# Attention heads taken four at a time instead of two, in one fused layer on one core

## The chip, the cores and the metric

The kernel runs on one core of one Trainium2 chip. The metric is the time on the device in microseconds (us). Engines: TensorE (PE, with weight loads shown as PEld), VectorE (DVE), ScalarE (ACT), GpSimd (POOL) and SyncE (SP), which issues DMAs here.

## The reference, cut to what matters

Two batch rows of 512 tokens with 256 features go through an adaptive layer norm, an attention with 16 heads of width 16 and a mixture of eight experts. The change touches the attention alone:

```python
logits = einsum('bnth,bnsh->bnts', q, k)
logits = cross_head(logits, pre...)     # + rank-2 mixing of the heads, per query and per key
probs = softmax(where(causal, logits, min))
probs = cross_head(probs, post...)      # the same mixing once more
o = einsum('bnts,bnsh->bnth', probs, v)
```

`cross_head` needs, for each query and each key, weighted sums over all 16 heads. Before the softmax these sums are worked out ahead (HQ, HK); after it they have to be gathered head by head.

## The kernel before

Per batch row b the 512 tokens are four tiles of 128. Causality leaves row tile t with t + 1 key tiles, and key tile s with 4 − s row tiles. A unit is a pair of heads with one tile t; 8 pairs by 4 tiles make 32 units, and units run t = 0, 1, 2, 3, then the next pair. "Width n" below means n tiles of 128 columns.

For each head of a unit:

- **Seed and term** (ACT, L628, L630): HQ times a per-row weight, into the head's PSUM bank (seed), and a second product into SBUF (term). Width t + 1. There are four logit banks, 0 to 3.
- **Scores** (PE, L1209): a contraction over 32 rows. The two heads stand in different 32-row groups of the array.
- **Key terms** (PE, L1217): 2(t + 1) full matmuls of HK by diagonals that POOL builds (L463), then one mask matmul (L1218).
- **Logits** (DVE, L879): bank plus term to SBUF, with the row minimum. Width t + 1.
- **Exponential** (ACT, L641), in place, with the row sum. Then the reciprocal (DVE, L889) and weights on POOL (L471, L474).
- **Query sums** (DVE, L900): two scalar_tensor_tensor of width t + 1 that add into Hp, one unit later.
- **Transposes** (PE, L1229), five units later, as matmuls with a scaled diagonal; s = t of that unit, width 4 − s, into bank 4 or 5.
- **Copy** (ACT, L650) of the transposed tile to SBUF and **key sums** (DVE, L912): two scalar_tensor_tensor of width 4 − s that read the same bank and add into Hk.
- **Values** (PE, L1242), six units later, with the heads in different 32-column groups, into bank 6 or 7. When two pairs are complete, ACT copies the bank (L656), PE transposes it (L1250) and DVE reads it (**own outputs**, L921, L922).

Each engine runs one queue in program order. Per unit PE runs logits(u), transposes(u − 5), values(u − 6); ACT runs products(u + 1), transposed(u − 5), exponentials(u); DVE runs the reciprocal of u − 1, logits(u), key_sums(u − 5), query_sums(u − 1). An fp32 matmul or weight load shows as two instructions in the trace. SP fetches the rows of a pair of heads into a half of QCg and KCg (L373).

Of the kernel before, what the change touches and what calls it, by code (L numbers as in the profile page):

```python
# [11 lines left out]
P = 128  # L12
F32 = mybir.dt.float32
BF16 = mybir.dt.bfloat16
ALU = mybir.AluOpType
# [30 lines left out]
def adaln_layer(nc, x, w_qkv, w_oT, dw1, qkw, dd_w, router_w, gate_w, up_w, down_w,  # L46
# [3 lines left out]
    T = BT // B  # L50
# [20 lines left out]
    with ExitStack() as ctx:  # L71
# [33 lines left out]
        assert EARLY % 2 == 0 and EARLY // 2 <= G  # L105
# [20 lines left out]
        def spare(n):  # L126
# [25 lines left out]
        XH = [[Xf[:, 0:TRI[TI]], late4[:, R * TRK[TI]:R * TRK[TI] + TRI[TI]]], [spare(TRI[TI]), spare(TRI[TI])]]  # L152
# [4 lines left out]
        ZT = [[Xf[:, TRI[TI] + 3 * P:TRI[TI] + 6 * P], Xf[:, TRI[TI]:TRI[TI] + 3 * P]],  # L157
              [hT[:, :, :, :].rearrange("p a k t -> p (a k t)"), Y[:, 0, :]]]
        PT = sb("PT", [P, 2, T])
        PTS = [[PT[:, 0, :], PT[:, 1, :]], [spare(T), spare(T)]]  # L160
        rowmin = sb("rowmin", [P, TI, 2])
        rowsum = sb("rowsum", [P, TI, 2])
        rsum = sb("rsum", [P, TI, 2])
        w1r = sb("w1r", [P, TI, R, 2])
# [3 lines left out]
        RD_T = [[RD[:, 2 * t:2 * t + 2, :] for t in range(TI)],  # L168
                [a.rearrange("p (j c) -> p j c", j=2) for a in (
                    Y[:, 1, 0:2 * P], Y[:, 1, 2 * P:4 * P], late4[:, R * TRK[TI] + TRI[TI]:],  # L170
                    qkw_s[:, :, :].rearrange("p c m -> p (c m)"))]]
# [15 lines left out]
        OT = spare(T)  # L187
        assert cut[0] <= E * EW
# [32 lines left out]
        d_rows = [sem("d_rows0"), sem("d_rows1")]  # L221
# [23 lines left out]
        logit_mm, logit_read, prod_ready = sem("logit_mm"), sem("logit_read"), sem("prod_ready")  # L245
# [16 lines left out]
        PAIRS = N // 2  # L262
        STEPS = PAIRS * TI

        T_LAG, K_LAG, V_LAG, O_LAG = 5, 5, 6, 7
# [3 lines left out]
        def at(u):  # L269

            return u % TI, u // TI

# [71 lines left out]
        def _(sp):  # L344
# [23 lines left out]
            def load_rows(b, g, p):  # L368

                q = b * PAIRS + 2 * g + p  # L370
                after(sp, logit_read, 2 * TI * (q - 1))
                for dst, src in ((QCg, QC), (KCg, KC)):
                    sp.dma_start(dst[64 * p:64 * p + 64, :], src[64 * p:64 * p + 64, g, :]).then_inc(d_rows[p], 16)  # L373

            for b in range(B):
                sp.wait_ge(stack_act, (b + 1) * 4 * TI)
                for g in range(G):
                    for p in range(2):
                        load_rows(b, g, p)
                        e = g * 2 + p  # L380
                        if b == B - 1 and e < EARLY:
# [22 lines left out]
        def _(pool):  # L404
# [32 lines left out]
            for b in range(B):  # L437
# [48 lines left out]
                for s in range(TI):  # L486
                    diagonals(0, s)
# [963 lines left out]
```

## Time and profile before

| | |
|---|---|
| median of 3 runs | 689.08 us (683.77 to 689.19) |
| the profiled execution | 682.28 us, span 680.5 us |
| busy, PE / DVE / ACT / POOL | 603.0 / 492.1 / 340.8 / 178.3 us |
| mean granted PE clock | 0.949 of 2.4 GHz |

Busy time of PE is modelled, as matmuls are pipelined: a busy share near 100% only says that some matmul was in flight. The two head loops stand from about 101.6 to 288 us (b = 0) and from about 352 to 537 us (b = 1).

### The profile page before, as it was taken

How to read it: one execution, taken by the hardware profiler on the slowest of the kernel's cores; microseconds unless marked ns; L12 is line 12 of the kernel's file. 1: busy time of each engine (PE TensorE's matmuls, PEld its weight loads, DVE VectorE, ACT ScalarE, POOL GpSimd, SP SyncE). 2: the span in 40 equal slices, each digit the busy share in tenths (PEclk: the TensorE clock that was granted, in tenths of full speed). 3: DMA queues.
4: the chain of work that ended last, by engine and by line, in shares of the span. 5: the costliest groups of instructions: out<-in, count | busy, mean ns of one | idle time of the engine just before them, and what ended most of it. 6: DMA issues, size and time to landing. Idle time of an engine off the chain costs nothing.

```text
span 680.5 us, 11500 instructions
## 1 busy us (share of the span) xinstructions
PE 603.0 (89%) x3788; PEld 453.3 (67%) x3788; DVE 492.1 (72%) x1269; ACT 340.8 (50%) x879; POOL 178.3 (26%) x290
## 2 busy tenths in 40 slices
PE   3999999899999998786988999999997785979990
PEld 1787657787787876475857878777775464646650
DVE  5444973889999999755766799999999647634434
ACT  2445628776768665210638577667782211313320
POOL 1000443333343323101424333333332002351104
PEclk9899998899999999899899999999998997689995
DMA  8200010000000000000023020000000430022214
GB/s 293 82 2 0 1 32 1 16 17 17 16 2 18 16 2 1 0 1 0 17 68 98 7 63 16 18 16 11 7 2 0 131 104 0 8 94 63 77 47 132
DMA packets 20474, 25.45 MB, mean 37 GB/s; under 512 B 3296, under 2 KB 16352, under 8 KB 20416
## 3 DMA queue, kind: packets, MB, share of 16 engines
q1 hardware_dynamic: 18928, 20.66, 10.1%
q0 software_dynamic: 1488, 4.07, 2.0%
q8 instruction: 31, 0.51, 0.3%
q14 instruction: 27, 0.22, 0.1%
HBM read 14.49 MB, written 6.03 MB: 30 GB/s over the span
## 4 chain that ended last, share of the span: by engine, by line
PE 77%; DVE 11%; issue 3%; DMA 2%; ACT 2%; POOL 2%; SPq 1%; POOLq 0%; DVEq 0%; ACTq 0%
PE bank L1217 23%; PE bank L1229 10%; PE bank L1209 7%; PE bank L1242 5%; PE bank L1376 4%; PE bank L1287 3%; PE bank L1292 3%; PE bank L1180 3%; PE bank L1169 2%; PE bank L1101 2%; PE bank L1392 2%; PE bank L1158 2%; DVE late L912 2%; PE bank L1110 2%; DVE early L900 1%
## 5 line engine op out<-in xcount | busy, mean ns | idle before, releaser
L1217 PEld LDWEIGHTS bank<-DG,HK 128*128 128x128 f32 x1280 | 156.9, 196 | 29.5 <-issue 22.1
L1217 PE MATMUL bank<-DG,HK 128*128 128x128 f32 x1280 | 171.2, 287 | 0.0
L912 DVE SCALAR_TENSOR_TENSOR late<-bank,W,late 128x512 f32<-128x512 f32 (+3 forms) x256 | 129.0, 546 | 13.2 <-ACT PT L650 2.9
L471 POOL TENSOR_TENSOR w1r<-W,rsum 128x4 f32<-128x4 f32 x64 | 12.9, 202 | 243.9 <-DVE rsum L889 243.9
L463 POOL TENSOR_TENSOR DG<-ident,W 128x512 f32<-128x512 f32 x64 | 72.0, 1131 | 8.3 <-DVE big L823 8.3
L628 ACT ACTIVATE bank<-HQ,W 128x128 f32<-128x128 f32 (+3 forms) x128 | 61.8, 513 | 19.1 <-PE bank L1196 19.1
L650 ACT ACTIVATE PT<-bank 128x512 f32<-128x512 f32 (+1 forms) x64 | 31.4, 491 | 79.6 <-PE bank L1229 79.2
L900 DVE SCALAR_TENSOR_TENSOR early<-big,w1r,early 128x128 f32<-128x128 f32 (+3 forms) x128 | 66.0, 556 | 1.1
L1209 PE MATMUL bank<-KCg,QCg 32*128 32x128 f32 (+3 forms) x256 | 52.2, 482 | 7.9 <-ACT Y L630 3.6
L1209 PEld LDWEIGHTS bank<-KCg,QCg 32*128 32x128 f32 x256 | 19.7, 183 | 33.8 <-issue 33.6
L641 ACT ACTIVATE big<-big,rowmin 128x128 f32<-128x128 f32 (+3 forms) x64 | 35.2, 552 | 7.0 <-DVE rowmin L879 7.0
L1030 DVE SCALAR_TENSOR_TENSOR Y<-Y,bank 128x256 f32<-128x256 f32 x23 | 9.7, 421 | 38.6 <-ACT Y L702 38.6
L448 POOL COPY late<-big 128x256 f32<-128x256 f32 x8 | 4.7, 588 | 121.9 <-issue 63.4
L900 DVE SCALAR_TENSOR_TENSOR early<-X,w1r,early 128x128 f32<-128x128 f32 (+3 forms) x64 | 34.8, 584 | 0.0
L900 DVE SCALAR_TENSOR_TENSOR early<-late,w1r,early 128x128 f32<-128x128 f32 (+3 forms) x64 | 32.5, 549 | 1.1
L650 ACT ACTIVATE big<-bank 128x384 f32<-128x384 f32 (+1 forms) x64 | 22.9, 377 | 16.0 <-PE bank L1229 14.1
L707 ACT ACTIVATE hT<-bank 128x256 f32<-128x256 f32 x23 | 8.8, 384 | 41.5 <-PE bank L1383 41.5
L676 ACT ACTIVATE hT<-bank 128x256 f32<-128x256 f32 x8 | 3.1, 384 | 52.2 <-PE bank L1298 52.2
L630 ACT ACTIVATE X<-HQ,W 128x128 f32<-128x128 f32 (+1 forms) x64 | 28.6, 494 | 0.0
L941 DVE TENSOR_TENSOR ou<-bank,W 128x256 f32<-128x256 f32 x16 | 6.0, 420 | 30.8 <-PE bank L1292 30.8
L1218 PE MATMUL bank<-mask_b,ident_b 128*128 128x128 bf16 x128 | 28.3, 221 | 0.0
L1376 PE MATMUL bank<-big,O 128*128 x60 | 28.2, 593 | 0.0
(229 smaller groups left out, 1269.4 us busy)
## 6 DMA issues: line engine op xcount, KB each, us to landing
QCg<-QC SPq DMA_DIRECT2D x16, 128.0 KB, 2.2
KCg<-KC SPq DMA_DIRECT2D x16, 128.0 KB, 2.3
big<-in_gate_w SPq DMA_DIRECT2D x8, 256.0 KB, 3.7
big<-in_up_w SPq DMA_DIRECT2D x8, 256.0 KB, 3.9
big<-in_down_w SPq DMA_DIRECT2D x8, 256.0 KB, 5.0
slots_in<-late SPq DMA_DIRECT2D x1, 1920.0 KB, 11.9
DG<-slots_in POOLq DMA_DIRECT2D x15, 128.0 KB, 2.3
slots_out<-PT SPq DMA_DIRECT2D x15, 128.0 KB, 1.7
```

Source lines behind the costliest of these rows:

```text
L463: pool.tensor_tensor(DG[:, q % 2, s, :, :, :], bc(bc(ident[:, :], 1, 2), 1, R), bc(w2, 3, P), ALU.mult).then_inc(pair_ready, 1)
L628: act.activation(bank[u % 2 * 2 + j][:, 0:P * (t + 1)], HQ[:, 0, TRI[t]:TRI[t + 1]], ACT.Copy, scale=weight(b * TI + t, 0, 2, 2 * q + j))
L630: ins = act.activation(ZT[u % 2][j][:, 0:P * (t + 1)], HQ[:, 1, TRI[t]:TRI[t + 1]], ACT.Copy, scale=weight(b * TI + t, 0, 3, 2 * q + j))
L641: act.activation(x, x, ACT.Exp, bias=rowmin[:, t, j:j + 1], scale=-1.0, accum_out=rowsum[:, t, j:j + 1]).then_inc(exp_done, 1)
L650: act.activation(PTS[u % 2][j][:, 0:P * (TI - s)], bank[4 + j][:, 0:P * (TI - s)], ACT.Copy).then_inc(pt_ready, 1)
L900: ins = dve.scalar_tensor_tensor(hp, XH[q % 2][j][:, TRI[t]:TRI[t + 1]], w1r[:, t, r, j:j + 1], hp, ALU.mult, ALU.add)
L912: ins = dve.scalar_tensor_tensor(hk, bank[4 + j][:, 0:P * (TI - s)], weight(b * TI + s, 3, r, 2 * q + j), hk, ALU.mult, ALU.add)
L1209: pe.matmul(bank[u % 2 * 2 + j][:, 0:P * (t + 1)], QCg[row:row + 32, P * t:P * (t + 1)], KCg[row:row + 32, 0:P * (t + 1)], start=False, st ...
L1217: pe.matmul(bk[:, s * P:(s + 1) * P], HK[:, r, off:off + P], DG[:, p, s, r, j, :], start=False, stop=False, skip_group_check=True)
L1229: mm = pe.matmul(bank[4 + j][:, (t - s) * P:(t - s + 1) * P], XH[q % 2][j][:, TRI[t] + s * P:TRI[t] + (s + 1) * P], RD_T[q % 2][t][:, j, : ...
L1242: mm = pe.matmul(bank[6 + g % 2][col:col + 32, P * s:T], VK[:, s, 2 * q + j, :, :].rearrange("p u h -> p (u h)"), PTS[u % 2][j][:, 0:P * ( ...
L1376: mm = pe.matmul(bank[n % 2][:, :], src[:, c, :], w[:, c, :], start=(c == 0), stop=(c == KT - 1))
```

## The change

A unit becomes a round: four heads (a group g) with one tile t, so 16 rounds per b, and each step is written per head j = 0 to 3.

- PE per round: values(u − 5) of four heads in four 32-column groups, scores(u) of four heads in four 32-row groups; then per head transposes(u − 4, j) and key_terms(u, j).
- DVE per head: logits(u, j), query_sums(u − 1, j), key_sums(u − 4, j). The reciprocal comes for two heads at a time. Own outputs follow j = 2 of a round with t = 0.
- ACT per head: transposed(u − 4, j), exponential(u, j), seed of the head five further on, term of the head four further on.
- Five logit banks (0, 1, 2, 3, 7) used in turn; own outputs use bank 6 alone. PTS, ZT and XH have one buffer per head j. QCg and KCg are fetched whole, for four heads.

The core of the diff:

```diff
-        XH = [[Xf[:, 0:TRI[TI]], late4[:, R * TRK[TI]:R * TRK[TI] + TRI[TI]]], [spare(TRI[TI]), spare(TRI[TI])]]
+        XH = [Xf[:, 0:TRI[TI]], late4[:, R * TRK[TI]:R * TRK[TI] + TRI[TI]], spare(TRI[TI]), spare(TRI[TI])]
...
-        PAIRS = N // 2
-        STEPS = PAIRS * TI
-
-        T_LAG, K_LAG, V_LAG, O_LAG = 5, 5, 6, 7
+        STEPS = G * TI
+        LOGIT_BANKS = (0, 1, 2, 3, 7)
+
+        T_LAG, V_LAG = 4, 5
...
+        def logit_bank(h):
+
+            return bank[LOGIT_BANKS[h % len(LOGIT_BANKS)]]
...
+            def load_rows(b, g):
+
+                U = b * STEPS + g * TI
+                after(sp, logit_mm, 4 * (U - 1) + 1)
                 for dst, src in ((QCg, QC), (KCg, KC)):
-                    sp.dma_start(dst[64 * p:64 * p + 64, :], src[64 * p:64 * p + 64, g, :]).then_inc(d_rows[p], 16)
+                    sp.dma_start(dst[:, :], src[:, g, :]).then_inc(d_rows, 16)
...
+                    load_rows(b, g)
+                    if b == B - 1:
...
+                def diagonals(g, p, s):
+
+                    U = b * STEPS + g * TI
+                    after(pool, logit_mm, 4 * (U if s > 0 else U - TI))
...
+                        sum_weights(u - 1, 1)
+                    if u < STEPS and (t < TI - 1 or g + 1 < G):
+                        for p in range(2):
+                            diagonals(*((g, p, t + 1) if t < TI - 1 else (g + 1, p, 0)))
+                    if u < STEPS:
+                        sum_weights(u, 0)
+                for i in range(TI * R):
+                    value_factors(i)
...
-                def products(u):
-
-                    t, q = at(u)
-                    after(act, logit_read, 2 * (b * STEPS + u - 1))
...
+                def seed(h):
+
+                    t, g = at(h // 4)
+                    after(act, logit_read, 4 * b * STEPS + h - len(LOGIT_BANKS) + 1)
+                    act.activation(logit_bank(4 * b * STEPS + h)[:, 0:P * (t + 1)], HQ[:, 0, TRI[t]:TRI[t + 1]], ACT.Copy, scale=weight(b * TI + t, 0, 2, 4 * g + h % 4)).then_inc(seed_ready, 1)
+
+                def term(h):
+
+                    t, g = at(h // 4)
+                    after(act, logit_read, 4 * b * STEPS + h - 3)
+                    act.activation(ZT[h % 4][:, 0:P * (t + 1)], HQ[:, 1, TRI[t]:TRI[t + 1]], ACT.Copy, scale=weight(b * TI + t, 0, 3, 4 * g + h % 4)).then_inc(term_ready, 1)
+
+                def exponential(u, j):
...
-                    after(act, rsum_ready, U - TI + 1)
-                    for j in range(2):
-                        x = XH[q % 2][j][:, TRI[t]:TRI[t + 1]]
-                        act.wait_ge(logit_read, 2 * U + j + 1)
...
+                    x = XH[j][:, TRI[t]:TRI[t + 1]]
+                    act.wait_ge(logit_read, 4 * U + j + 1)
+                    act.activation(x, x, ACT.Exp, bias=rowmin[:, t, j:j + 1], scale=-1.0, accum_out=rowsum[:, t, j:j + 1]).then_inc(exp_done, 1)
+
+                def transposed(u, j):
+
+                    s, g = at(u)
+                    act.wait_ge(pt_mm, 4 * (b * STEPS + u) + j + 1)
+                    act.activation(PTS[j][:, 0:P * (TI - s)], bank[4 + j % 2][:, 0:P * (TI - s)], ACT.Copy).then_inc(pt_ready, 1)
...
-                products(0)
-                products(1)
-                for u in range(STEPS + V_LAG + 1):
-                    t, q = at(u)
-                    if 1 <= u and u + 1 < STEPS:
-                        products(u + 1)
-                    if 0 <= u - T_LAG < STEPS:
-                        transposed(u - T_LAG)
-                    if u < STEPS:
-                        exponentials(u)
-                    if u - V_LAG >= 0 and (u - V_LAG) % (2 * TI) == 2 * TI - 1:
-                        own_copied((u - V_LAG) // (2 * TI))
+                    act.activation(OT, bank[6][:, :], ACT.Copy).then_inc(own_T, 1)
+
+                for h in range(len(LOGIT_BANKS)):
+                    seed(h)
+                for h in range(4):
+                    term(h)
+                for u in range(STEPS + V_LAG):
+                    if u >= V_LAG and (u - V_LAG) % TI == TI - 1:
+                        own_copied((u - V_LAG) // TI)
+                    for j in range(4):
+                        if 0 <= u - T_LAG < STEPS:
+                            transposed(u - T_LAG, j)
+                        if u < STEPS:
+                            exponential(u, j)
+                            h = 4 * u + j
+                            if h + len(LOGIT_BANKS) < 4 * STEPS:
+                                seed(h + len(LOGIT_BANKS))
+                            if h + 4 < 4 * STEPS:
+                                term(h + 4)
...
+                    h = 4 * U + j
+                    dve.wait_ge(logit_mm, h + 1)
+                    dve.wait_ge(term_ready, h + 1)
+                    after(dve, hp_added, h - 4 * TI + 1)
+                    dve.sem_inc(dve_step, 1)
+                    dve.tensor_tensor_reduce(out=XH[j][:, TRI[t]:TRI[t + 1]], in0=logit_bank(h)[:, 0:P * (t + 1)], in1=ZT[j][:, 0:P * (t + 1)],
+                                             scale=1.0, scalar=3e38, op0=ALU.add, op1=ALU.min,
...
-
...
+                    dve.wait_ge(exp_done, 4 * U + 2 * p + 2)
+                    after(dve, rd_ready, 2 * (U - TI) + p + 1)
+                    dve.reciprocal(rsum[:, t, 2 * p:2 * p + 2], rowsum[:, t, 2 * p:2 * p + 2]).then_inc(rsum_ready, 1)
...
+                def key_sums(u, j):
+
+                    s, g = at(u)
+                    h = 4 * (b * STEPS + u) + j
+                    dve.wait_ge(pt_ready, h + 1)
+                    after(dve, hk_added, h)
+                    for r in range(R):
+                        hk = Hk[:, r, TRK[s]:TRK[s + 1]]
+                        ins = dve.scalar_tensor_tensor(hk, bank[4 + j % 2][:, 0:P * (TI - s)], weight(b * TI + s, 3, r, 4 * g + j), hk, ALU.mult, ALU.add)
+                    ins.then_inc(hk_added, 1)
...
-                for u in range(STEPS + O_LAG + 1):
-                    if 0 <= u - 1 < STEPS:
-                        sums_inverted(u - 1)
-                    if u < STEPS:
-                        logits(u)
-                    if 0 <= u - K_LAG < STEPS:
-                        key_sums(u - K_LAG)
-                    if 0 <= u - 1 < STEPS:
-                        query_sums(u - 1)
-                    if u - O_LAG >= 0 and (u - O_LAG) % (2 * TI) == 2 * TI - 1:
-                        own_outputs((u - O_LAG) // (2 * TI))
+                for u in range(STEPS + V_LAG):
+                    if 1 <= u < STEPS + 1:
+                        sums_inverted(u - 1, 1)
+                    for j in range(4):
+                        if j == 3 and u < STEPS:
+                            sums_inverted(u, 0)
+                        if u < STEPS:
+                            logits(u, j)
+                        if 1 <= u < STEPS + 1:
+                            query_sums(u - 1, j)
+                        if 0 <= u - T_LAG < STEPS:
+                            key_sums(u - T_LAG, j)
+                        if j == 2 and u >= V_LAG and (u - V_LAG) % TI == TI - 1:
+                            own_outputs((u - V_LAG) // TI)
...
-                for i in range(4):
+                for i in LOGIT_BANKS:
...
+                def scores(u):
+
+                    t, g = at(u)
...
+                        pe.wait_ge(d_rows, 32 * (b * G + g + 1))
+                    pe.wait_ge(seed_ready, 4 * U + 4)
                     pe.sem_inc(pe_step, 1)
-                    for j in range(2):
-                        row = 64 * p + 32 * j
-                        pe.matmul(bank[u % 2 * 2 + j][:, 0:P * (t + 1)], QCg[row:row + 32, P * t:P * (t + 1)], KCg[row:row + 32, 0:P * (t + 1)],
+                    for j in range(4):
+                        row = 32 * j
+                        pe.matmul(logit_bank(4 * U + j)[:, 0:P * (t + 1)], QCg[row:row + 32, P * t:P * (t + 1)], KCg[row:row + 32, 0:P * (t + 1)],
...
+                def key_terms(u, j):
+
+                    t, g = at(u)
+                    U, p = b * STEPS + u, j // 2
+                    bk = logit_bank(4 * U + j)
+                    pe.wait_ge(pair_ready, 2 * TI * (b * G + g) + 2 * t + p + 1)
+                    for s in range(t + 1):
+                        dg = DG[:, p, s, :, j % 2, :] if s > 0 else DG0[g % 2][:, p, :, j % 2, :]
+                        for r in range(R):
+                            off = TRK[s] + P * (t - s)
+                            pe.matmul(bk[:, s * P:(s + 1) * P], HK[:, r, off:off + P], dg[:, r, :], start=False, stop=False, skip_group_check=True)
+                    pe.matmul(bk[:, t * P:(t + 1) * P], ident_b[:, :], mask_b[:, :], start=False, stop=True, skip_group_check=True).then_inc(logit_mm, 1)
+
+                def transposes(u, j):
+
+                    s, g = at(u)
+                    h = 4 * (b * STEPS + u) + j
+                    pe.wait_ge(rd_ready, 2 * (h // 4 - s + TI - 1) + j // 2 + 1)
+                    after(pe, hk_added, h - 1)
+                    for t in range(s, TI):
+                        mm = pe.matmul(bank[4 + j % 2][:, (t - s) * P:(t - s + 1) * P], XH[j][:, TRI[t] + s * P:TRI[t] + (s + 1) * P],
+                                       RD_T[t][j // 2][:, j % 2, :], start=True, stop=True)
+                    mm.then_inc(pt_mm, 1)
...
+                def values(u):
+
+                    s, g = at(u)
...
-                    pe.wait_ge(rd_ready, U - s + TI)
-                    for j in range(2):
-                        after(pe, hk_added, 2 * (U - 1) + j + 1)
-                        after(pe, pt_ready, 2 * (U - 1) + j + 1)
-                        for t in range(s, TI):
...
-                def values(u):
...
-                    if s == 0 and p == 0:
-                        after(pe, own_read, b * G + g - 1)
-                    pe.wait_ge(pt_ready, 2 * U + 2)
...
+                    if s == 0:
+                        after(pe, own_read, b * G + g)
+                    pe.wait_ge(pt_ready, 4 * U + 4)
+                    for j in range(4):
+                        mm = pe.matmul(bank[6][32 * j:32 * j + 32, P * s:T], VK[:, s, 4 * g + j, :, :].rearrange("p u h -> p (u h)"), PTS[j][:, 0:P * (TI - s)],
+                                       start=(s == 0), stop=(s == TI - 1), tile_position=(0, 32 * j), skip_group_check=True)
                     mm.then_inc(pv_mm, 1)
...
-                for u in range(STEPS + O_LAG + 1):
+                for u in range(STEPS + V_LAG):
+                    if u >= V_LAG:
+                        values(u - V_LAG)
                     if u < STEPS:
-                        logits(u)
...
-                    if 0 <= u - V_LAG < STEPS:
-                        values(u - V_LAG)
...
+                        scores(u)
+                    for j in range(4):
+                        if 0 <= u - T_LAG < STEPS:
+                            transposes(u - T_LAG, j)
+                        if u < STEPS:
+                            key_terms(u, j)
+                        if j == 1 and u >= V_LAG and (u - V_LAG) % TI == TI - 1:
+                            own_transposes((u - V_LAG) // TI)
```

## Rows read from the trace of the kernel before

**Rows 1.** Windows: busy us and instructions of PE, PEld, DVE, ACT, POOL; PEclk, DMA, GB/s.
```profile
187.69:229.87 42.18, 42.04 (x326) 32.98 (x325) 39.19 (x107) 30.74 (x81) 14.13 (x24) 1.00 0.06 14
272.90:276.90 4.00, 3.98 (x20) 3.33 (x20) 3.96 (x7) 1.12 (x2) 1.56 (x2) 0.57 0.00 0
```
**Rows 2.** The page's chain that ended last, by engine and by line.
```profile
PE 77%; DVE 11%; issue 3%; DMA 2%; ACT 2%; POOL 2%; SPq 1%; POOLq 0%; DVEq 0%; ACTq 0%
PE bank L1217 23%; PE bank L1229 10%; PE bank L1209 7%; PE bank L1242 5%; PE bank L1376 4%; PE bank L1287 3%; PE bank L1292 3%; PE bank L1180 3%; PE bank L1169 2%; PE bank L1101 2%; PE bank L1392 2%; PE bank L1158 2%; DVE late L912 2%; PE bank L1110 2%; DVE early L900 1%
```
**Rows 3.** Waits from 187.69 to 229.87 us: total us, times, longest.
```profile
DVE big L879 <- PE bank L1218: 0.7, 1, 0.7
DVE late L879 <- PE bank L1218: 0.6, 1, 0.6
DVE late L912 <- DVE late L912: 0.5, 1, 0.5
```
**Rows 4.** Timeline of PE from 142 to 167 us: start us, us, instructions merged.
```profile
155.05 1.05 PE L1242 MATMUL bank<-PT,VK 128*32 128x512 f32 x4
156.03 1.13 PE L1209 MATMUL bank<-KCg,QCg 32*128 32x512 f32 x4
157.09 2.05 PE L1217 MATMUL bank<-DG,HK 128*128 128x128 f32 x16
...
159.04 2.00 PE L1217 MATMUL bank<-DG,HK 128*128 128x128 f32 x16
...
161.97 0.84 PE L1242 MATMUL bank<-big,VK 128*32 128x384 f32 x4
162.74 0.49 PE L1209 MATMUL bank<-KCg,QCg 32*128 32x128 f32 x4
163.16 0.71 PE L1217 MATMUL bank<-DG,HK 128*128 128x128 f32 x4
```
**Rows 5.** Timeline of DVE from 213 to 223 us.
```profile
213.62 2.92 DVE L912 SCALAR_TENSOR_TENSOR late<-bank,W,late 128x512 f32<-128x512 f32 x4
216.46 1.26 DVE L900 SCALAR_TENSOR_TENSOR early<-big,w1r,early 128x128 f32<-128x128 f32 x4
217.63 0.16 DVE L889 RECIPROCAL rsum<-rowsum 128x2 f32<-128x2 f32 x1
217.71 0.54 DVE L879 CUSTOM_DVE_ANT_0 big<-bank,X 128x384 f32<-128x384 f32 x1
...
218.65 2.38 DVE L912 SCALAR_TENSOR_TENSOR late<-bank,W,late 128x384 f32<-128x384 f32 x4
220.95 1.79 DVE L900 SCALAR_TENSOR_TENSOR early<-big,w1r,early 128x256 f32<-128x256 f32 x4
222.66 0.42 DVE L921 TENSOR_TENSOR O<-bank,DD 128x256 f32<-128x256 f32 x1
```
**Rows 6.** The page's groups of ACT: busy us, mean ns of one.
```profile
L628 ACT ACTIVATE bank<-HQ,W 128x128 f32<-128x128 f32 (+3 forms) x128 | 61.8, 513 | 19.1 <-PE bank L1196 19.1
L650 ACT ACTIVATE PT<-bank 128x512 f32<-128x512 f32 (+1 forms) x64 | 31.4, 491 | 79.6 <-PE bank L1229 79.2
L641 ACT ACTIVATE big<-big,rowmin 128x128 f32<-128x128 f32 (+3 forms) x64 | 35.2, 552 | 7.0 <-DVE rowmin L879 7.0
L650 ACT ACTIVATE big<-bank 128x384 f32<-128x384 f32 (+1 forms) x64 | 22.9, 377 | 16.0 <-PE bank L1229 14.1
```
**Rows 7.** Timeline from 113 to 123 us, before the first transposes.
```profile
113.96 0.22 PE L1218 MATMUL bank<-mask_b,ident_b 128*128 128x128 bf16 x1
114.37 0.56 DVE L879 CUSTOM_DVE_ANT_0 late<-bank,X 128x384 f32<-128x384 f32 x1 [0.88 <-PE bank L1218]
114.97 0.61 ACT L641 ACTIVATE late<-late,rowmin 128x384 f32<-128x384 f32 x1 [0.37 <-DVE rowmin L879]
...
122.69 0.84 PE L1209 MATMUL bank<-KCg,QCg 32*128 32x256 f32 x4 [1.80 <-ACT Y L630]
```
**Rows 8.** The page's DMA issues: count, KB each, us to landing.
```profile
QCg<-QC SPq DMA_DIRECT2D x16, 128.0 KB, 2.2
big<-in_gate_w SPq DMA_DIRECT2D x8, 256.0 KB, 3.7
```

More of the change, by code:

```diff
@@ L104, in adaln_layer @@
         EARLY = 4
[L105 removed]
+        assert EARLY == G
         big = sb("big", [P, E * EW])
@@ L903, in key_sums @@
-                def key_sums(u):
-                    s, q = at(u)
-                    U = b * STEPS + u
-                    for j in range(2):
-                        dve.wait_ge(pt_ready, 2 * U + j + 1)
-                        after(dve, hk_added, 2 * U + j)
-                        for r in range(R):
-                            hk = Hk[:, r, TRK[s]:TRK[s + 1]]
-                            ins = dve.scalar_tensor_tensor(hk, bank[4 + j][:, 0:P * (TI - s)], weight(b * TI + s, 3, r, 2 * q + j), hk, ALU.mult, ALU.add)
-                        ins.then_inc(hk_added, 1)
+                    h = 4 * U + j
@@ L1210, in logits @@
                                   start=False, stop=False, tile_position=(row, 0), skip_group_check=True)
-                    pe.wait_ge(pair_ready, TI * Q + t + 1)
-                    for j in range(2):
-                        bk = bank[u % 2 * 2 + j]
-                        for s in range(t + 1):
-                            for r in range(R):
-                                off = TRK[s] + P * (t - s)
-                                pe.matmul(bk[:, s * P:(s + 1) * P], HK[:, r, off:off + P], DG[:, p, s, r, j, :], start=False, stop=False, skip_group_check=True)
-                        pe.matmul(bk[:, t * P:(t + 1) * P], ident_b[:, :], mask_b[:, :], start=False, stop=True, skip_group_check=True).then_inc(logit_mm, 1)
@@ L1220, in transposes @@
-                def transposes(u):
-                    s, q = at(u)
-                    U = b * STEPS + u
-                    pe.wait_ge(rd_ready, U - s + TI)
-                    for j in range(2):
-                        after(pe, hk_added, 2 * (U - 1) + j + 1)
-                        after(pe, pt_ready, 2 * (U - 1) + j + 1)
-                        for t in range(s, TI):
-                            mm = pe.matmul(bank[4 + j][:, (t - s) * P:(t - s + 1) * P], XH[q % 2][j][:, TRI[t] + s * P:TRI[t] + (s + 1) * P],
-                                           RD_T[q % 2][t][:, j, :], start=True, stop=True)
-                        mm.then_inc(pt_mm, 1)
```

160 lines of the change are left out of this document (54 added, 106 removed).

## The prediction

> **What bounds the kernel now.** I read the chain that ended last first: PE holds 77% of it, L1217 alone 23% [rows 2]. Then the windows: four heads take 42.18 us in the steady part, and in it PE is busy 42.04, DVE 39.19, ACT 30.74 and POOL 14.13 [rows 1]. Then the waits of that stretch: DVE waits 0.7 + 0.6 us for PE and 0.5 us for itself, 1.8 in all [rows 3]. So PE sets the pace, and DVE is only 1.8 us behind it: if PE were free of charge, four heads could not fall below 42.18 − 1.8 = 40.4 us. There are eight such groups of four heads (four per b), so the best case is 8 × 1.8 = 14 us.
>
> **What the change takes off PE.** Key terms, masks and transposes are the same in number. Values and scores go from eight rounds of two heads to four rounds of four. Starts in [rows 4]: values of width 4 hold PE 156.03 − 155.05 = 0.98 us, of width 3 0.77; scores of width 4 hold it 1.06, of width 1 0.42. The slope of scores is (1.06 − 0.42)/3 = 0.21 us per width for four instructions (two heads, two each). A key term costs (159.04 − 157.09)/16.9, say 0.116 us per instruction of width 1, so four in series would give 0.46 per width: two heads already run side by side. Four heads could run in the time of two. Per pair, values and scores of widths 1 to 4 take about 2.80 + 2.95 = 5.75 us, so PE's work per group falls by up to 5.75 to some 36.4 us. The bounds: nothing more than for two heads, or two waves (0.21 more per width, 20 widths, 4.3 us per group). I take 0.2 us a round for the additional weight loads, near the lower end, since two already overlap.
>
> Beside the row, a rule of the Trainium skill: "TensorE: Matmul & The Clock Gate", Part 3, gives 3.07 for four row tiles at N = 512 instead of 4. As an estimate from that page, four heads would then cost some 1.3 times one, about 1.3 us more per group. No run here shows four yet.
>
> **What DVE pays.** Its instructions keep number and shape. Starts in [rows 5] give for one scalar_tensor_tensor 0.71, 0.575, 0.43 and 0.29 us at widths 4, 3, 2, 1; logits 0.46 at width 3, so about 0.21, 0.34, 0.46, 0.60 for widths 1 to 4. One head's slot is logits(t + 1), query sums of the tile before and key sums (4 − t):
>
> - t = 0: 0.21 + 4 × 0.71 = 3.05
> - t = 1: 0.34 + 2 × 0.29 + 2 × 0.575 = 2.07
> - t = 2: 0.46 + 4 × 0.43 = 2.19
> - t = 3: 0.60 + 2 × 0.575 + 2 × 0.29 = 2.34
>
> Four heads: 4 × 9.65 = 38.6, plus reciprocals 8 × 0.08 and own outputs 0.8: 40.0, which agrees with 40.4.
>
> **What it adds: a closed loop through three engines.** Here I chose where to look. In program order scores(u + 1) stand behind values(u − 4). Values need the copy (u − 4, 3), and scores need the seed of head (u + 1, 3). On ACT both stand behind the exponential of (u, 2): the order there is exponential(u, 2), seed(u + 1, 3), term(u + 1, 2), copy(u − 4, 3). That exponential needs DVE's logits of (u, 2). So from logits (u, 2) to logits (u + 1, 0) runs a chain in which DVE has only two heads of work to do. Before, ACT made the products of unit u + 1 behind the exponentials of u − 1, a whole unit ahead. Even so, before the first transposes PE once waited 1.80 us for a product [rows 7].
>
> Latencies, [rows 7]: mask matmul start to logits start 114.37 − 113.96 = 0.41, so from the first key-term instruction 0.116 each plus 0.52; logits to exponential 0.60 at width 3, so 0.38, 0.50, 0.60, 0.73. ACT to PE 0.06, a small step.
>
> ACT's durations [rows 6]: exponential mean 0.55 (0.40, 0.50, 0.60, 0.70), seed mean 0.51 (0.35 to 0.68, some 0.05 less back to back), term alike, copy mean (0.491 + 0.377)/2 = 0.43 (0.28, 0.38, 0.49, 0.60). In a group each width comes once.
>
> From logits (u, 2) to logits (u + 1, 0):
>
> - t = 0: on ACT 0.38 + 0.40 + 0.39 + 0.40 + 0.60 + 0.06 = 2.2; values, scores 0.98 + 0.66 + 0.2; transposes 6 × 0.116; key terms 8 × 0.116 + 0.52. Sum 6.2.
> - t = 1: 2.6 + 0.76 + 0.85 + 0.2 + 0.46 + 1.91 = 6.8
> - t = 2: 2.9 + 0.61 + 1.06 + 0.2 + 0.23 + 2.38 = 7.4
> - t = 3: 2.4 + 0.34 + 0.43 + 0.2 + 0.93 + 0.98 = 5.3
>
> At t = 0 a second wait is later: own outputs are read by DVE only after j = 2, and bank 6 is now alone, so values of the next group wait until 3.05 + 0.8 + 0.05 = 3.9 us after logits (u, 2), and the sum is 3.9 + 0.98 + 0.66 + 0.2 + 0.70 + 1.45 = 7.9.
>
> The other half of a round, logits (u, 0) to (u, 2), is DVE's, except that transposes of head h wait for the key sums of head h − 2 (two banks): 0.05 + 0.116 × (14, 16, 18) + 0.52 = 2.19, 2.43, 2.66 at t = 1, 2, 3 for the second step. So 6.1, 4.26, 4.62, 5.0.
>
> Per group: 6.1 + 7.9 + 4.26 + 6.8 + 4.62 + 7.4 + 5.0 + 5.3 = 47.4 us against 42.18. DVE then idles some 7 us of it, PE about 10.
>
> **The ends of the loop.** For b = 0, starting from seeds and terms at 102.8: five seeds and one term delay the first logits to 105.8 (105.56 before). Rounds 0 to 3 have no transposes; the same chain without copy and values gives 6.8, 7.4, 9.0, 8.0, together 31.2. Rounds 4 to 15 are three groups, the first without own outputs: 3 × 47.4 − 1.6 = 140.6. Then a tail: round 16 is DVE's (4 × 2.84 + 0.8 = 12.2); rounds 17 to 19 take turns on two banks, transposes, copy, key sums: 5.3 + 4.5 + 3.5; the last values and own outputs 2.7. That is 28.2. The end is 105.8 + 31.2 + 140.6 + 28.2 = 305.8 against about 288, so 17.8 us per b and 35.6 in all.
>
> **What is hidden.** QCg and KCg are now 256 KB each; such a load lands in 3.7 us [rows 8], issued when the key terms (u, 0) of a group's last round are done. Scores need them some 7 us later; without that cover it would be 1 to 2 us for each of six groups. The loads of the experts for b = 1 stand behind the rows on SP's queue and have tens of microseconds. POOL's diagonals (1.0 us each, two a round) and its two reciprocal steps fill under 4 us of a round of 10 to 14. Value factors move behind the loop on POOL, about 5 us under a tail of 28. Five masks instead of four: 0.2 us.
>
> **Sum.** The profiled execution took 682.28 us, 6.8 below the median of 689.08. 682.3 + 35.6 = 717.9. As the repeated runs lie somewhat higher, I predict 720.
>
> **Rivals.**
>
> - *DVE becomes the bound and is fed without a break* (faster). The loop above would have to be shorter than two heads of DVE work. That decides at a chain of 4.3 to 4.8 us for t = 1 and 2 where I sum 6.8 and 7.4: ACT would have to run some 2.5 us ahead. For it: DVE is the engine with the least slack but one, and PE's saving is real. Then 682.3 − 14 = 668. Chance 0.12. The Trainium skill, "TensorEngine Tiling (Array Packing)", PSUM Bottleneck, says the same in general: packing speeds TensorE and not the reading of PSUM, which then limits.
> - *The two effects cancel*: the chain is 4 to 5 us a group shorter than summed, as activations overlap more: 682 ± 7. Chance 0.08.
> - *The clock falls.* When PE idled between short bursts before the last transposes, the following 4 us ran at a granted 0.57, that is mostly at 1.2 GHz [rows 1]. In the changed loop PE idles over 1 us per head at t = 0 and some 2.4 us before values that wait for own outputs. If a group's t = 1 round ran so, its 3.8 us of PE in the chain double: six times 3 to 4 us, 735 to 745. Chance 0.15.
> - *Four heads run in two waves*: 4.3 − 0.8 = 3.5 us more per group, 28 in all: about 748. Against it, the slope of 0.21. Chance 0.05.
>
> The forecast itself has 0.60, with its own range 700 to 736. The range 695 to 742 leaves out the faster rival and most of the two waves. A few per cent in activations or in 32 chains of 6 to 8 us is 10 us either way. Faster by over 1%: 0.13; within 1% (about what can be told here): 0.06; slower: 0.81.
>
> **What would show it.** The period of four heads 47 us, not 40 or 42; DVE's busy share of the loop at about 0.83, with its idle time before L879's successor at j = 0 of a round, released by PE; PE idle before values, released by ACT's copy, and by DVE's own outputs once a group; scores of four heads at about 1.1 to 1.3 us for width 4; granted clock 1.0 in the steady part. A period under 41 us would refute the chain; a clock under 0.9 in the loops would put the clock in its place; scores of 2 us would be two waves.

## The result and the profile after

| | before | after |
|---|---|---|
| median | 686.42 us (4 runs) | 742.69 us (4 runs, 740.18 to 746.41) |
| ratio | | 1.083, 95% interval 1.074 to 1.092 |
| profiled execution | 682.28, span 680.5 | 740.18, span 738.5 |
| busy, PE / DVE / ACT / POOL | 603.0 / 492.1 / 340.8 / 178.3 | 577.5 / 506.1 / 342.6 / 189.4 |
| mean granted clock | 0.949 | 0.927 |

The change costs 56 us. In `two_waves` below, the profiled one of six executions was in a slower state, over 1.5% above the fastest, and is left out of its median. PE has 25 us less to do and DVE 14 more, though the change gives DVE no instruction more (x1269 in both).

Where the 58.0 us of span went, read from PE's first starts in both traces:

| stretch | before | after | |
|---|---|---|---|
| start to the first scores | 104.17 | 106.00 | +1.8 |
| loop b = 0, first scores to the first transposes behind the loop | 183.85 | 209.00 | +25.2 |
| between the loops | 66.2 | 67.9 | +1.7 |
| loop b = 1 | 182.69 | 208.26 | +25.6 |
| behind it, to the router | 37.9 | 41.7 | +3.8 |

The windows of after (columns as in [rows 1]): rounds 0 to 3, one group of four heads in the steady part, round 16 of the tail, the rest of the tail, and the stage behind the loop.

```profile
106.00:137.85 31.85, 25.07 (x209) 22.01 (x209) 17.44 (x60) 25.00 (x66) 10.61 (x18) 0.95 0.05 17
185.22:233.53 48.31, 37.01 (x328) 30.60 (x324) 41.68 (x107) 30.77 (x81) 15.57 (x25) 1.00 0.03 12
281.00:293.70 12.70, 6.29 (x45) 5.20 (x44) 12.66 (x25) 3.69 (x7) 8.89 (x12) 0.85 0.00 0
293.70:315.00 21.30, 14.51 (x85) 8.82 (x85) 14.03 (x30) 5.21 (x13) 0.00 (x0) 0.74 0.00 1
315.00:348.00 33.00, 27.30 (x121) 22.44 (x122) 14.85 (x40) 4.54 (x12) 0.00 (x0) 0.92 0.00 0
```

Against [rows 1], four heads take 48.31 us instead of 42.18. PE is busy 37.01 of them where it was 42.04, so the saving is real (5.0 us) and comes to nothing: PE now idles 11 us. DVE is busy 41.68, 2.49 more than in [rows 1], with the same 107 instructions, and idles 6.6. Nobody is full, the picture of a chain that passes through several engines. The page's chain says so too: 44% PE where [rows 2] had 77%.

```profile
PE 44%; DVE 22%; issue 15%; ACT 10%; POOL 5%; DMA 2%; SPq 1%; DVEq 1%; POOLq 0%; ACTq 0%
```

Some of the waits of that group (185.22 to 233.53 us; total, times, longest), and PE's timeline in it:

```profile
PE bank L1242 <- DVE late L919: 6.9, 5, 2.3
DVE X L888 <- PE bank L1233: 5.4, 4, 2.5
PEld bank L1254 <- ACT big L654: 3.1, 3, 1.3
```

```profile
197.91 0.62 PE L1254 MATMUL bank<-PT,VK 128*32 128x512 f32 x2 [1.92 <-DVE O L929]
...
198.90 0.71 PE L1219 MATMUL bank<-KCg,QCg 32*128 32x256 f32 x8
...
210.07 0.52 PE L1254 MATMUL bank<-PT,VK 128*32 128x384 f32 x2 [0.86 <-ACT big L654]
...
221.64 0.41 PE L1254 MATMUL bank<-PT,VK 128*32 128x256 f32 x2 [1.08 <-ACT big L654]
...
222.21 1.14 PE L1219 MATMUL bank<-KCg,QCg 32*128 32x512 f32 x8
223.28 0.49 PE L1242 MATMUL bank<-late,X 128*128 128x128 f32 x2
```

These are the two waits that were forecast: values wait for ACT's copy of head 3, and once a group for DVE's own outputs (1.92). Scores of four heads at width 4 hold PE 223.28 − 222.21 = 1.07 us; two heads took 1.06 [rows 4].

What was not forecast stands on DVE and POOL at 202 us, first DVE, then POOL:

```profile
202.00 2.24 DVE L908 SCALAR_TENSOR_TENSOR early<-X,w1r,early 128x128 f32<-128x128 f32 x2
...
205.55 0.60 DVE L908 SCALAR_TENSOR_TENSOR early<-late,w1r,early 128x128 f32<-128x128 f32 x2
```

```profile
202.00 2.09 POOL L466 TENSOR_TENSOR DG<-ident,W 128x512 f32<-128x512 f32 x2
```

The same two query sums of width 1 take 0.60 us alone and 2.24 beside POOL's two diagonals, starting and ending with them. On the page, the three groups of query sums of after, then those of before:

```profile
L908 DVE SCALAR_TENSOR_TENSOR early<-big,w1r,early 128x128 f32<-128x128 f32 (+3 forms) x128 | 73.8, 616 | 0.0
L908 DVE SCALAR_TENSOR_TENSOR early<-X,w1r,early 128x128 f32<-128x128 f32 (+3 forms) x64 | 48.7, 800 | 0.0
L908 DVE SCALAR_TENSOR_TENSOR early<-late,w1r,early 128x128 f32<-128x128 f32 (+3 forms) x64 | 33.3, 559 | 0.0
```

```profile
L900 DVE SCALAR_TENSOR_TENSOR early<-big,w1r,early 128x128 f32<-128x128 f32 (+3 forms) x128 | 66.0, 556 | 1.1
L900 DVE SCALAR_TENSOR_TENSOR early<-X,w1r,early 128x128 f32<-128x128 f32 (+3 forms) x64 | 34.8, 584 | 0.0
L900 DVE SCALAR_TENSOR_TENSOR early<-late,w1r,early 128x128 f32<-128x128 f32 (+3 forms) x64 | 32.5, 549 | 1.1
```

155.8 against 133.3 us: 22.5 more. Key sums, which read PSUM and SBUF, stay at 540 ns (L919; 546 before). The reciprocal starts POOL on its weights and diagonals. Behind the logits DVE went on with key sums in the old order; in the new one it goes on with query sums, and these meet the diagonals. They also meet POOL's smaller products: at 209.84 us the pair of width 1 takes 1.01 us beside weights of 0.61 us (POOL L478, 209.82).

### The profile page after: what moved, and what is told of

Same layout as the page of the kernel before. It is cut to its first block, busy times and chain, and to the rows that moved or that the text cites. A ratio compares the mean times of both kernels' runs of the same rounds, so it can differ in the third digit from the quotient of the medians.

```text
span 738.5 us, 11503 instructions
## 1 busy us (share of the span) xinstructions
PE 577.5 (78%) x3790; PEld 445.7 (60%) x3790; DVE 506.1 (69%) x1269; ACT 342.6 (46%) x879; POOL 189.4 (26%) x290
## 4 chain that ended last, share of the span: by engine, by line
PE 44%; DVE 22%; issue 15%; ACT 10%; POOL 5%; DMA 2%; SPq 1%; DVEq 1%; POOLq 0%; ACTq 0%
PE bank L1232 7%; DVE late L919 6%; DVE early L908 6%; PE bank L1242 5%; PE bank L1391 4%; PE bank L1254 3%; PE bank L1302 3%; PE bank L1219 3%; PE bank L1307 3%; ACT bank L633 2%; PE bank L1111 2%; PE bank L1407 2%; PE bank L1120 2%; ACT big L648 2%; POOL DG L466 2%
## 5 line engine op out<-in xcount | busy, mean ns | idle before, releaser
L919 DVE SCALAR_TENSOR_TENSOR late<-bank,W,late 128x512 f32<-128x512 f32 (+3 forms) x256 | 128.1, 540 | 10.7 <-ACT PT L654 6.5
L1232 PE MATMUL bank<-DG,HK 128*128 128x128 f32 x1024 | 134.9, 281 | 0.0
L1232 PEld LDWEIGHTS bank<-DG,HK 128*128 128x128 f32 x1024 | 125.9, 195 | 4.2 <-issue 3.6
L475 POOL TENSOR_TENSOR w1r<-W,rsum 128x4 f32<-128x4 f32 x64 | 13.9, 217 | 265.8 <-DVE rsum L898 265.8
L633 ACT ACTIVATE bank<-HQ,W 128x128 f32<-128x128 f32 (+3 forms) x128 | 65.0, 511 | 19.5 <-PE bank L1206 19.5
L1242 PE MATMUL bank<-RD,big 128*128 128x128 f32 x96 | 20.8, 332 | 41.9 <-DVE late L919 41.5
L888 DVE CUSTOM_DVE_ANT_0 X<-bank,hT 128x128 f32<-128x128 f32 (+3 forms) x32 | 15.7, 490 | 53.2 <-PE bank L1233 44.8
L1254 PE MATMUL bank<-PT,VK 128*32 128x512 f32 (+3 forms) x128 | 26.1, 490 | 28.0 <-ACT big L654 16.6
L654 ACT ACTIVATE PT<-bank 128x512 f32<-128x512 f32 (+3 forms) x64 | 27.3, 427 | 32.4 <-PE bank L1242 31.7
L1232 PE MATMUL bank<-big,HK 128*128 128x128 f32 x256 | 39.9, 280 | 0.0
L648 ACT ACTIVATE X<-X,rowmin 128x128 f32<-128x128 f32 (+3 forms) x32 | 18.0, 562 | 46.4 <-DVE rowmin L888 46.4
L1219 PE MATMUL bank<-KCg,QCg 32*128 32x128 f32 (+3 forms) x256 | 26.7, 486 | 15.3 <-ACT bank L633 11.9
L654 ACT ACTIVATE big<-bank 128x512 f32<-128x512 f32 (+3 forms) x64 | 26.9, 421 | 23.6 <-PE bank L1242 23.6
L1232 PEld LDWEIGHTS bank<-big,HK 128*128 128x128 f32 x256 | 34.6, 196 | 0.0
```

The lines of the kernel that those rows point to most:

```text
L633: act.activation(logit_bank(4 * b * STEPS + h)[:, 0:P * (t + 1)], HQ[:, 0, TRI[t]:TRI[t + 1]], ACT.Copy, scale=weight(b * TI + t, 0, 2, 4 ...
L648: act.activation(x, x, ACT.Exp, bias=rowmin[:, t, j:j + 1], scale=-1.0, accum_out=rowsum[:, t, j:j + 1]).then_inc(exp_done, 1)
L654: act.activation(PTS[j][:, 0:P * (TI - s)], bank[4 + j % 2][:, 0:P * (TI - s)], ACT.Copy).then_inc(pt_ready, 1)
L919: ins = dve.scalar_tensor_tensor(hk, bank[4 + j % 2][:, 0:P * (TI - s)], weight(b * TI + s, 3, r, 4 * g + j), hk, ALU.mult, ALU.add)
L1219: pe.matmul(logit_bank(4 * U + j)[:, 0:P * (t + 1)], QCg[row:row + 32, P * t:P * (t + 1)], KCg[row:row + 32, 0:P * (t + 1)], start=False, ...
L1232: pe.matmul(bk[:, s * P:(s + 1) * P], HK[:, r, off:off + P], dg[:, r, :], start=False, stop=False, skip_group_check=True)
```

## The experiments

Each row is one kernel: its median, the ratio to the kernel before run beside it, and the difference to the 742.7 of after (for the last two to the kernel before, as named). The four executions of after lie 6.2 us apart, so the −3.1 of own_early and the +2.9 of delay_j0 are not clear of the noise; tail_fill's −5.5 is, narrowly (735.5 to 737.5 against 740.2 to 746.4). Where a difference is small, the loops in the two traces are compared as well; both loops of after take 209.0 + 208.3 = 417.3 us.

| kernel | us | ratio [95%] | difference |
|---|---|---|---|
| key_first | 726.06 | 1.061 [1.055, 1.066] | −16.6 |
| no_rebuild | 723.6 | 1.056 [1.052, 1.060] | −19.1 |
| copy_first | 733.57 | 1.071 [1.067, 1.076] | −9.1 |
| own_early | 739.55 | 1.078 [1.070, 1.086] | −3.1 |
| delay_j2 | 755.66 | 1.105 [1.098, 1.112] | +13.0 |
| delay_j0 | 745.55 | 1.088 [1.083, 1.093] | +2.9 |
| two_waves | 770.68 | 1.128 [1.122, 1.133] | +28.0 |
| tail_fill | 737.14 | 1.074 [1.067, 1.080] | −5.5 |
| all3 | 704.62 | 1.026 [1.020, 1.033] | −38.1 |
| all3_fill | 698.78 | 1.019 [1.016, 1.023] | −43.9 |
| before_query_first | 724.42 | 1.055 [1.048, 1.062] | +39 to before |
| before_fill | 685.9 | 1.001 [0.998, 1.005] | +0.4 to before |

**DVE's order: key sums ahead of query sums.**

```diff
-                        if 1 <= u < STEPS + 1:
-                            query_sums(u - 1, j)
                         if 0 <= u - T_LAG < STEPS:
                             key_sums(u - T_LAG, j)
+                        if 1 <= u < STEPS + 1:
+                            query_sums(u - 1, j)
```

> Only the order on DVE changes: logits, key sums, query sums. Contention theory: in the changed kernel a query sum of two SBUF inputs that falls on POOL's building of diagonals takes 2.24 us for a pair of width 1 where 0.60 is usual, in the rounds t = 1, and 2.23 where 1.40 is usual at t = 0; some 2.4 us per group of four heads. Key sums read PSUM, so put first they cover POOL's time: the period of a group falls from 48.3 to about 46, the run from 740 to about 720. Chain theory alone (the way through ACT and PE sets every round, DVE has slack): the period stays within 0.7 us of 48.3 and the run within 6 us.

726.06, −16.6; the two loops take 403.3 us, 13.9 less. All query sums on the page fall from 155.8 to 138.3 us. DVE's timeline in it shows the pair of query sums behind the key sums, clear of the diagonals that POOL builds from 198.73 on:

```profile
200.68 1.14 DVE L919 SCALAR_TENSOR_TENSOR late<-bank,W,late 128x384 f32<-128x384 f32 x2
201.73 0.61 DVE L908 SCALAR_TENSOR_TENSOR early<-X,w1r,early 128x128 f32<-128x128 f32 x2
```

That alone doesn't settle the cause, since key sums first also free the transposes' two banks sooner. So the other side was changed.

**DVE's order kept, POOL's diagonals taken out.** This kernel leaves out all diagonals but the first groups'; later rounds use old ones, so its results are not the reference's.

```diff
-                    pool.tensor_tensor(DG...).then_inc(pair_ready, 1)
+                    if b == 0 and g < (1 if s > 0 else 2):
+                        pool.tensor_tensor(DG...).then_inc(pair_ready, 1)
+                    else:
+                        pool.sem_inc(pair_ready, 1)
```

> The changed kernel, in which GpSimd builds the diagonals of the inner factors (DG<-ident,W, 24 of them at 1.2 us) only for the first groups; later rounds use the old ones, so the values are not those of the reference. VectorE's order and everything else stay. Theory (VectorE's query sums from X and W, both in SBUF, stand still while GpSimd writes such a diagonal; the rows of the changed kernel have 2.24 us beside it where 0.60 is usual): early<-X falls from a mean of 800 ns to under 620, the period from 48.3 to 45 to 46.5 us, the time by 12 to 22 us. Rival (the order with key sums first gained its 16.6 us only because it frees the transposed block's bank sooner, and GpSimd costs VectorE nothing): under 4 us, early<-X unchanged.

723.6, −19.1. The window of one group and the page's group:

```profile
182.53:228.31 45.78, 37.02 (x328) 30.60 (x324) 39.16 (x107) 30.63 (x81) 6.61 (x17) 1.00 0.03 13
```

```profile
L911 DVE SCALAR_TENSOR_TENSOR early<-X,w1r,early 128x128 f32<-128x128 f32 (+3 forms) x64 | 33.7, 566 | 0.0
```

PE's and ACT's work is as in after; DVE is busy 2.52 us less (41.68 − 39.16) and the group is 2.53 us shorter. The loops shrink by 6.7 and 9.8 us, 16.5 in all, the rest of the span by 1.8; DVE's query sums by 15.0 of the 22.5 that they had gained. What remains stands beside POOL's weights and value factors, which this kernel still makes. In neither trace does PE wait for one of the diagonals that are left out, so the gain is not a wait of PE for POOL that went away. So a diagonal that stops DVE costs its length on the path. The Trainium skill, "SBUF — State Buffer", Who interferes with whom, says that a VectorE instruction with two SBUF inputs contends with a GpSimd instruction that reads SBUF, and one with at most one SBUF input, outside the two-port modes, doesn't. The 800 against 566 ns of query sums (X and early in SBUF) and the 540 of key sums (one input in PSUM) agree.

**The same order put into the kernel before.**

```diff
-                    if 0 <= u - K_LAG < STEPS:
-                        key_sums(u - K_LAG)
                     if 0 <= u - 1 < STEPS:
                         query_sums(u - 1)
+                    if 0 <= u - K_LAG < STEPS:
+                        key_sums(u - K_LAG)
```

> The kernel before, with query sums ahead of key sums on DVE. POOL's diagonals (1.04 us each unit) then fall on query sums of two SBUF inputs. Contention theory: DVE loses about 1 us in a unit, 8 us in a group of four heads, against a slack of 1.8 us: 20 to 45 us slower than before. Rival, the order costs nothing where two heads share a unit: within 5 us of before.

724.42, +39 us, from two lines exchanged. Its trace at 205.5 us, DVE, then POOL:

```profile
205.55 1.67 DVE L900 SCALAR_TENSOR_TENSOR early<-X,w1r,early 128x256 f32<-128x256 f32 x2
```

```profile
205.50 1.04 POOL L463 TENSOR_TENSOR DG<-ident,W 128x512 f32<-128x512 f32 x1
```

Its query sums total 167.1 us on the page (85.2 + 49.4 + 32.5), 33.8 more than before's, and its two loops grow by 37.5. Without the diagonals this order was not run in the kernel before, so that the 33.8 is their doing is read from the durations. Two lines in another order thus cost more than the 25.5 us of PE time that the change saves.

**The chain through ACT: let it run ahead, or delay it.** In copy_first ACT makes copy(j + 1) and the seed ahead of exponential(j), so nothing that values or scores need stands behind exponential(u, 2).

```diff
+                        if j < 3 and 0 <= u - T_LAG < STEPS:
+                            transposed(u - T_LAG, j + 1)
+                        if h + len(LOGIT_BANKS) < 4 * STEPS:
+                            seed(h + len(LOGIT_BANKS))
                         if u < STEPS:
                             exponential(u, j)
```

> Only the order on ACT changes: per head the copy of the next head's transposed tile, the seed, then the exponential and the term, so that neither the last copy nor the last seed of a round stands behind an exponential and a term. Chain theory: the wait of the values for the copy at t = 1, 2, 3 (0.86, 1.08, 0.44 us) disappears, about 1.9 us per group, 15 us in all, and the four rounds without transposes get shorter by 0.5 to 0.7 us each. Rival, DVE with its contention sets the pace: no more than 3 us.

733.57, −9.1, where 15 us in the groups and some 5 in the first rounds were expected, and in the two traces the loops differ by only 2.5 us (417.3 against 414.8). The wait before values is gone from the group's list, and another stands there (184.89 to 232 us):

```profile
ACT big L654 <- PE bank L1244: 9.2, 6, 2.5
```

ACT now stands before the copy until PE has transposed, with the exponential behind it; the t = 0 round grew from 13.68 to 14.97 us.

The delays add one ACT copy of 0.6 us behind the exponential of head 2, or of head 0, in each of the 32 rounds:

```diff
                             exponential(u, j)
+                            if j == 2:
+                                act.activation(IDLE, HQ[:, 0, 0:T], ACT.Copy)
```

> One additional copy of width 4 on ACT (about 0.6 us) after the exponential of head 2 in each round; its result is used nowhere. Chain theory: it stands in the chain of the rounds t = 1, 2, 3 and lengthens a group by up to 1.8 us, 14 us in all, and the rounds before the first transposes by some 5 us more: about 19 us slower than the changed kernel. Rival, ACT has slack as its busy share of 0.64 in the loop suggests: under 5 us.

> The same additional copy after the exponential of head 0. Chain theory: head 0 is not on the way from logits of head 2 to the next round, so the steady rounds keep their length, and only the first four rounds of each loop, which ACT sets, grow: about 5 us slower than the changed kernel, against 19 for the copy after head 2. Rival, ACT's total work matters: both delays cost the same.

+13.0 and +2.9 us, so 10.1 us between two kernels with the same work: it costs more at head 2, where the forecast's chain crosses ACT, than at head 0. In the traces the loops say it more clearly. They take 437.0 and 423.2 us, 19.7 and 5.9 more than after's, where 19 and 5 were expected; that the time of delay_j2 rose by less is due to stretches outside the loops, which were 6 us shorter in this execution than in after's.

**Own outputs ahead of the logits of head 2.**

> Only DVE's own outputs move, from behind the key sums of head 2 to ahead of its logits. Chain theory: the values of the next group then wait some 3 us less for bank 6; the wait of 1.9 us for the own outputs goes, but DVE still has two heads of 3.05 us and a reciprocal to do, so about 1 us per group with own outputs, six of them: 5 to 6 us faster than the changed kernel. Rival, the wait is covered anyway: within 2 us.

739.55, −3.1, and 3.2 us in the loops, where 5 to 6 was expected. Over the whole span the list has this wait six times, 11.4 us in all; most of it is met again one step later.

**Two waves.** One full-array matmul between the scores of head 1 and head 2:

```diff
+                        if j == 1:
+                            pe.matmul(logit_bank(4 * U)[:, P * t:P * (t + 1)], ident_b[:, :], mask_b[:, :], start=False, stop=False, skip_group_check=True)
```

> The changed kernel with one more full-array mask matmul of 128 columns between head 1 and head 2 in each tile's scores, so that the four heads' row strips can only be used two and two; what is computed stays. Theory A (the four strips do run together, and that is worth what two waves cost): the scores of a full group grow from 1.07 us towards 2 x 0.6 to 2 x 1.06 with the extra matmul's own 0.06 to 0.25 on top, 0.3 to 1.0 us a round in the chain, so 48.3 becomes 49.5 to 52.5 and the time grows by 10 to 32 us. Theory B (columns go in at one rate whatever the strips, so four-wide gives nothing): only the extra matmul counts, under 0.3 us a round, 2 to 9 us in all.

770.68, +28.0. Its PE timeline at width 4:

```profile
183.28 1.13 PE L1219 MATMUL bank<-KCg,QCg 32*128 32x512 f32 x4
184.34 0.23 PE L1222 MATMUL bank<-mask_b,ident_b 128*128 128x128 bf16 x1
```

The first two heads hold PE 1.06 us, the matmul 0.16, and the other two follow with another 1.06. Four heads in 1.07 us is therefore real use of all four strips, and it sits in the chain: the group between two scores of width 4 takes 51.51 us (183.28 to 234.79) where after takes 48.31 (173.90 to 222.21). That is 3.2 more; the forecast's price for two waves was 3.5 us a group, 28 in all. Part of the 28.0 is clock, though: the granted mean of this kernel's executions was 0.90 to 0.91, that of after's 0.905 to 0.927.

**The clock in the tail.** Dummy matmuls where TensorE waits for VectorE behind the last step:

```diff
+                        if u > STEPS and u < STEPS + T_LAG or u == STEPS and j >= 2:
+                            for _ in range(3):
+                                pe.matmul(bank[0]..., ident_b[:, :], bc(mask_b[:, :], 1, TI), start=True, stop=True)
```

> After each head's transposes in the rounds behind the last logits (from head 2 of the first of them on) PE runs three additional bf16 matmuls of 512 columns into bank 0, whose values nobody reads: 0.75 us at the full clock, placed where PE otherwise waits. Clock theory: the tail of the loop, 34.0 us with a granted clock of 0.85 and then 0.74, and the stage behind it, come back to 1.0; the tail gets 3 to 5 us shorter per loop and the stage behind 1 to 3 us, 8 to 14 us in all. Rival, the tail is long from its waits alone: the fillers change nothing or cost some us.

737.14, −5.5, where 8 to 14 was expected. Tail and stage behind it:

```profile
281.00:314.90 33.90, 26.09 (x178) 16.82 (x176) 27.24 (x55) 9.36 (x23) 8.88 (x12) 0.95 0.00 1
314.90:348.00 33.10, 25.84 (x124) 20.86 (x124) 16.23 (x43) 4.28 (x12) 0.10 (x1) 0.99 0.00 0
```

The clock of the tail rises from 0.85 and 0.74 to 0.95, and the tail is as long as ever: 33.9 against 34.0 us. What gets shorter is the stage behind, whose clock goes from 0.92 to 0.99; between and behind the loops 67.9 and 41.7 us become 66.2 and 39.5.

**All three reorderings, and with fillers.**

> The three reorderings together: key sums before query sums, copy and seed before the exponential, own outputs before the logits of head 2. If contention, chain and own wait are separate causes, the gains add or more than add (16.6 + 9 + 5 = 31 us: 712); worked out by the rounds the period of a group would be 43 to 44 us and the run about 703. Rival, one shared cause that each reordering removes alone: no better than 724.

704.62, −38.1, more than the 16.6 + 9.1 + 3.1 = 28.8 of the three alone: behind the wait that one of them removes, another is met, which the others remove. The first two full groups of b = 1:

```profile
395.58:437.48 41.90, 36.04 (x322) 30.22 (x321) 38.37 (x103) 31.04 (x83) 14.17 (x24) 1.00 0.10 33
437.48:480.28 42.80, 36.48 (x328) 30.61 (x324) 39.47 (x107) 30.94 (x82) 14.18 (x24) 1.00 0.10 32
```

The first has no own outputs (x103); the second has them, as [rows 1] has, and its 42.80 us are nearly the 42.18 of [rows 1], though DVE still idles 3.3. What is left is mostly at the ends. Loop b = 0 takes 193.15 us against 183.85: the first four heads 31.94 against 37.70, three groups 127.4 against 126.6, and the rest 33.8 against 19.5. Transposes four rounds of four heads late leave some 14 us more behind the last key terms, of which the quick start gives back 6.

> The three reorderings together (key sums first; the next head's copy, seed and exp first on ScalarE; own outputs before the logits of head 2) and, on top, dummy matmuls in the rounds behind the last step, where TensorE waits for VectorE. Theory (the granted clock in the stage behind the loop falls because TensorE idles in the tail): 3 to 8 us less than the 704.6 of the three alone, so 697 to 702, and still 1 to 2.5 per cent above the kernel before. Rival (the fillers stand in the chain and cost what they give): 703 to 708.

698.78, another −5.8, and still 1.9% behind the kernel before.

> The kernel before with the same dummy matmuls in its tail. Its clock there was 0.91 and behind it 1.00, so there is little to win: 0 to 4 us less than the kernel before, ratio 0.994 to 1.000. If the fillers of the changed kernel gained something other than clock, the same 5 us would show here: ratio 0.992.

685.9, ratio 1.001: nothing to win in the kernel before, whose stage behind the loop runs at 1.00 already (288 to 320 us). No version of the changed kernel tried here beats the kernel before.

## Why the prediction missed

720 was said, 695 to 742; 742.69 came, 0.7 above the range. The direction and the main chain held. One term was missing, and the two ends of the loop were mis-sized. Against the sum's own 717.9 the profiled execution is 22.3 us longer.

**The step that failed** is "Its instructions keep number and shape", and with it "The other half of a round, logits (u, 0) to (u, 2), is DVE's", priced with query sums that nothing slows. Number and shape hold, the durations don't. The sum counts from logits to logits, so the traces are read the same way (starts of L888 and, in no_rebuild, of L891; us for t = 0, 1, 2, 3):

| | forecast | after | no_rebuild |
|---|---|---|---|
| logits of head 0 to head 2 | 6.1, 4.26, 4.62, 5.0 | 6.54, 5.86, 4.68, 4.94 | 5.75, 4.24, 4.59, 4.94 |
| logits of head 2 to the next round | 7.9, 6.8, 7.4, 5.3 | 7.52, 6.53, 7.11, 5.13 | 7.51, 6.52, 7.10, 5.13 |
| four heads | 47.4 | 48.31 | 45.78 |

- **The half that is DVE's** took 1.6 us more than summed at t = 1 and 0.4 more at t = 0. These are the two rounds in which POOL's diagonals meet query sums of X for more than a moment, and without the diagonals the half is as summed or shorter. Beside the kernel before it is 2.49 us of DVE per group, 20 us over eight groups, and 16 to 19 us of the time go when either side of the clash is moved away. The order of two steps was read as free.
- **The half that crosses ACT** held in every round within 0.4 us, with the diagonals and without. Waits before values are released by the copy (0.86, 1.08) and by own outputs (1.92), and the delays show the path. It was summed 1.1 us too long, of which 0.8 is "I take 0.2 us a round for the additional weight loads": they cost nothing, 1.07 against 1.06.
- **"Four heads: 47.4 us"** is therefore near 48.31 partly by luck: 1.6 us too long in its own terms, and 2.5 missing.
- **"Rounds 0 to 3: 31.2."** From logits to logits 33.1 came (107.43 to 140.56), of which the first round has 8.2 where 6.8 was summed. In it ACT's first exponential stands behind a load of its table of 1.28 us (107.52), for which the sum had no term. The loop also began 1.6 us later than the 105.8 of the forecast.
- **"That is 28.2", the tail.** From DVE's round 16 on it took 31.3 (283.66 to 315.00). Round 16 held: 12.6 against 12.2. The turns between transposes, copy and key sums on two banks, with the last values, were summed at 16.0 and took 18.7. POOL is idle there and a clock of 0.95 left the tail as long, so neither accounts for it; which of the passings from engine to engine costs more than was summed was not measured.
- **The clock.** The 742.69 lies in the 735 to 745 that this rival gave, but not for its reason: the t = 1 round ran at 1.00, as the forecast had it. The clock fell in the tail, and what it cost, 5.5 us, it cost in the stage behind, for which the sum had no term.
- **What was called hidden.** The loads of QCg and KCg were: the 256 KB land in 2.2 and 2.4 us, and no wait of the group's list names them. The value factors were not quite: POOL makes them from 285.56 to 292.02 us, in round 16, and two pairs of query sums beside them take 1.97 and 1.96 us where their neighbours take 1.40, 1.1 us per b.
- **The faster rival** (DVE fed without a break) needed a period near 40.4. Even all three reorderings reach only 41.9 without and 42.8 to 43.0 with own outputs.

For b = 0 the misses add up: 1.6 at the start, 1.9 in the first four rounds, 2.5 in three groups, 3.1 in the tail, 9.2 us in all. Loop b = 1 grew as much as loop b = 0 (25.6 and 25.2), and between and behind the loops lie another 5.5.

Of the 56 us, then: 16 to 19 the clash of DVE and POOL, 5.5 the clock, and together with the two waits in the chain 44 us, which reordering and fillers take back. The last 12 to 13 lie at the loops' ends and come with late transpositions in fours; that no run took them away leaves this part read from the traces. The causes overlap, so single shares add up only roughly.

## What to carry to other kernels

Before two steps on VectorE are exchanged, look at what GpSimd does at that moment: here an operation with two SBUF inputs beside a GpSimd operation that reads SBUF was held up, and no list of waits named it, only a mean duration that grew. When the bound engine is relieved by work in larger blocks, sum the chain once around the new loop, and the tail that the larger block leaves; a saving on an engine that then idles was worth nothing here. Test a chain by a delay put at two places, and test a sum that fits by taking away a cause that it left out.

## What the runs showed of the hardware

- Query sums of 0.60 us took 2.24 while GpSimd wrote two diagonals of 2.09 us in all; the pair ended 0.15 us behind them. In the kernel before, the exchange of two steps on VectorE alone cost 39 us (5.5%).
- Four matmul strips of 32 rows took 1.07 us at 512 columns, two took 1.06, and with a full-array matmul between the second and the third the two pairs ran one after the other, 1.06 us each.
- The granted clock of a stage went with how busy TensorE was in the one before it: the stage behind the tail ran at 0.92 after a tail at 0.85 and 0.74 (PE busy 20.80 of 34.0 us), and at 0.99 after one at 0.95 (26.09 of 33.9), without any change of its own.
